# Layer 1 attention: probabilities as the stationary operand, V with a column of ones moving, one normalisation per unit

**Profiler page.** One profiled execution on the slowest core, in us unless ns is written; L12 is line 12 of the kernel. 1 busy time (PEld: TensorE's weight loads), 2 busy tenths in 40 slices (PEclk: granted clock), 3 DMA queues, 4 the chain that ended last, 5 costly groups with the idle time before them and its releaser, 6 DMA issues. The chain is left out here.

```text
span 156.3 us, 3533 instructions; the slowest of 8 cores (152.5 to 156.3 us)
## 1 busy us (share of the span) xinstructions
PE 136.3 (87%) x1204; PEld 109.6 (70%) x1204; DVE 96.7 (62%) x278; ACT 109.3 (70%) x333; POOL 20.0 (13%) x40
## 2 busy tenths in 40 slices
PE   7199789999999999999999997869888667999863
PEld 6167376789887798798889887647765555766752
DVE  0275639989899569986789426776753334344230
ACT  3137654899987979689989671788998146787602
POOL 3130393000001000200000312100021100200020
PEclk9999987999999999999999999999999997555999
DMA  4899999910000000000000000000000000000000
GB/s 89 190 295 282 287 303 362 332 42 6 0 0 4 0 0 4 0 2 4 0 4 0 2 0 4 0 0 2 0 4 0 0 4 0 0 0 2 4 2 17
DMA packets 4001, 8.79 MB, mean 56 GB/s; under 512 B 816, under 2 KB 1552, under 8 KB 3856
## 3 DMA queue, kind: packets, MB, share of 16 engines
q1 hardware_dynamic: 3584, 7.88, 16.9%
q0 software_dynamic: 112, 0.39, 1.1%
q10 hardware_dynamic: 288, 0.29, 0.9%
HBM read 8.50 MB, written 0.07 MB: 55 GB/s over the span
## 5 line engine op out<-in xcount | busy, mean ns | idle before, releaser
L819 ACT ACTIVATE probs<-bank,neg_max 128x256 f32<-128x256 f32 x96 | 45.0, 486 | 8.1 <-DVE neg_max L917 6.6
L917 DVE TENSOR_REDUCE neg_max<-bank 128x2 f32<-128x512 f32 x48 | 31.8, 683 | 10.2 <-PE bank L655 7.7
L673 PE MATMUL bank<-ident,probs 128*128 128x128 f32 x192 | 31.5, 299 | 1.4 <-ACT probs L819 1.3
L831 ACT ACTIVATE probsT<-bank 128x512 f32<-128x512 f32 x47 | 28.4, 615 | 3.5 <-PE bank L673 3.4
L673 PEld LDWEIGHTS bank<-ident,probs 128*128 128x128 f32 x192 | 23.6, 153 | 6.7 <-ACT probs L819 3.0
L925 DVE TENSOR_SCALAR probs<-probs,rd 128x256 f32<-128x256 f32 x64 | 21.5, 378 | 1.1
L819 ACT ACTIVATION_READ_ACCUMULATOR probs<-bank,neg_max 128x1 f32 x96 | 20.8, 217 | 0.0
L701 PE MATMUL bank<-probsT,v 128*64 128x128 f32 x256 | 17.5, 279 | 0.0
L466 POOL TENSOR_TENSOR rstd<-ve,half_neg 128x1 f32<-128x1 f32 x10 | 5.7, 576 | 82.3 <-DVE ve L879 82.3
L701 PEld LDWEIGHTS bank<-probsT,v 128*64 128x64 f32 x256 | 13.6, 136 | 2.4 <-issue 1.2
L725 PE MATMUL bank<-wo_s,o_un 128*128 128x128 f32 x80 | 12.7, 289 | 0.0
(11 more groups left out here) (105 smaller groups left out, 221.4 us busy)
## 6 DMA issues: line engine op xcount, KB each, us to landing
wo_s<-in_wo SPq DMA_DIRECT2D x1, 1024.0 KB, 15.4
probsT<-in_wqk_sa SPq DMA_DIRECT2D x3, 256.0 KB, 8.3
wv_sa_s<-in_wv_sa SPq DMA_DIRECT2D x1, 512.0 KB, 9.7
wq_ca_s<-in_wq_ca SPq DMA_DIRECT2D x1, 512.0 KB, 12.6
wo_s<-in_wo SPq DMA_DIRECT2D x1, 512.0 KB, 15.0
vcols<-in_vcols SPq DMA_DIRECT2D x1, 512.0 KB, 16.4
w_0s<-in_w SPq DMA_DIRECT2D x1, 512.0 KB, 16.4
wqk_sa_s<-in_wqk_sa SPq DMA_DIRECT2D x1, 512.0 KB, 17.0
```

The lines of the kernel that those rows point to most:

```text
L673: last = nc.tensor.transpose(t_bank[g % 2][:, kb * 256 + j * P:kb * 256 + (j + 1) * P], probs[:, g % 4, j, kb * P:(kb + 1) * P], ident[:, :])
L819: last = fn(probs[:, g % 4, j, :], score_bank[score_bank_of(g)][:, j * S:(j + 1) * S], ACT.Exp, bias=neg_max[:, g % 4, j:j + 1], accum_out ...
L831: fn(probsT[:, g % 4, :, :].rearrange("p a b -> p (a b)"), t_bank[g % 2][:, :], ACT.Copy).then_inc(t_copied_act, 1)
L917: nc.vector.tensor_reduce(neg_max[:, g % 4, :], scores, AX.X, ALU.max, negate=True).then_inc(max_done, 1)
```

**Old kernel.**

| what | value |
| --- | --- |
| time, median of 3 runs | 159.49 us (158.78 to 159.69) |
| time of the profiled execution | 158.45 us |
| its span, slowest core (core 0) | 156.3 us |
| spans of the eight cores | 152.5 to 156.3 us |
| granted TensorE clock, core 0; core 7; core 3 | 0.945; 0.965; 0.998 |
| busy, core 0: TensorE; VectorE; ScalarE; GpSimd | 136.3; 96.7; 109.3; 20.0 us |
| probsT copies on ScalarE, whole kernel | 47, 28.4 us |
| dummies (56 matmul records, two for each dummy) | 11.3 us |

**Task.**

```python
def _mha(q_in, kv_in, wq, bq, wk, bk, wv, bv, wo, bo):       # layer 1
    q = (q_in @ wq.T + bq).reshape(b, -1, 16, 8).transpose(0, 2, 1, 3)
    k = (kv_in @ wk.T + bk).reshape(b, -1, 16, 8).transpose(0, 2, 1, 3)
    v = (kv_in @ wv.T + bv).reshape(b, -1, 16, 8).transpose(0, 2, 1, 3)
    p = softmax(einsum('bhqd,bhkd->bhqk', q, k) * 8 ** -0.5, axis=-1)
    o = einsum('bhqk,bhkd->bhqd', p, v).transpose(0, 2, 1, 3).reshape(b, -1, 128)
    return o @ wo.T + bo
h = _layernorm(x, ln1_g, ln1_b);  x = x + _mha(h, h, ...)          # unit 4
h = _layernorm(x, ln2_g, ln2_b);  x = x + _mha(h, context, ...)    # unit 5
h = _layernorm(x, ln3_g, ln3_b);  x = x + gelu(h @ w1.T + b1) @ w2.T + b2
```

**Modification.** In layer 1 each head's transposed probabilities (128 keys by 128 queries) become the stationary operand, and V, eight columns of a head with a ninth column of ones, moves. The result has a query per partition and nine columns per head: eight of the output and the row sum. After the last PV of a unit VectorE takes the reciprocals of the 16 sums and multiplies all heads by them (NO), TensorE transposes the result (OT), VectorE copies it, and one product makes the output projection (op). The tasks R and the per-block sums in layer 1 go, and wo1 and vcols shrink from four tiles to one. VectorE takes over probsT copies in units 4 and 5, layer 1 uses three score banks in place of two, the dummies write to a free part of the PV bank, and their number falls from 28 to 23 in the list of TensorE, with other places; the order of some tasks changes on all engines, in layer 0 too.

```diff
-                        else:
-                            for kb in range(TT):
-                                for j in range(4):
-                                    last = mm(pv_bank[SLOT * j:SLOT * (j + 1), 0:P], V1[cross][:, kb, 4 * i + j, :],
-                                              probsT[:, (g + j // 2) % 4, kb, (j % 2) * P:(j % 2 + 1) * P],
-                                              start=(kb == 0), stop=(kb == TT - 1), tile_position=(0, SLOT * j))
...
+                            for j, h in enumerate(heads_of(u, g % BLOCKS)):
                                 for kb in range(TT):
+                                    last = mm(pv_bank[:, h * V_COLS:(h + 1) * V_COLS], probsT[:, g % 4, kb, j * P:(j + 1) * P], V1[cross][:, kb, h, :],
+                                              start=(kb == 0), stop=(kb == TT - 1))
                         last.then_inc(pv_done, 1)
-                    elif kind == "R":
+                        if i == 3:
+                            pv_read = (o_normed, nth(o_normed, "NO", u, 0))
+                    elif kind == "OT":
                         b = side(task)
-                        pe.wait_ge(rd_spread, nth(rd_spread, *task))
-                        nc.tensor.transpose(b[:, 0:P], rd_wide[:, i % 2, :, :].rearrange("p a b -> p (a b)"), ident[:, :]).then_inc(side_ready, 1)
+                        pe.wait_ge(o_normed, nth(o_normed, "NO", u, 0))
+                        nc.tensor.transpose(b[:, 0:P], o_q[:, :, :].rearrange("p a b -> p (a b)"), ident[:, :]).then_inc(side_ready, 1)
+                    elif kind == "op":
...
+                        mm(b[:, 0:D], o_t[:, :], wo1_s[:, UNITS[u][1], :], start=True, stop=True).then_inc(o_part, 1)
...
-                        for k in range(4):
-                            last = mm(b[:, 0:D], vcols[:, i, k, :], wo1_s[:, i, k, :], start=(k == 0), stop=(k == 3))
-                        last.then_inc(side_ready, 1)
+                        mm(b[:, 0:D], vcols[:, i, :], wo1_s[:, i, :], start=True, stop=True).then_inc(side_ready, 1)
...
+                            if u < 4:
+                                last = fn(probs[:, g % 4, j, :], scores, ACT.Exp, bias=neg_max[:, g % 4, j:j + 1], accum_out=den[:, g % 4, j:j + 1])
+                            else:
+                                last = fn(probs[:, g % 4, j, :], scores, ACT.Exp, bias=neg_max[:, g % 4, j:j + 1])
...
+                    elif kind == "NO":
+                        dve.wait_ge(pv_done, nth(pv_done, "PV", u, 3))
+                        out_of_pv = pv_bank[:, 0:HEADS * V_COLS].rearrange("p (h d) -> p h d", h=HEADS)
+                        nc.vector.reciprocal(rd1[:, :], out_of_pv[:, :, 8]).then_inc(rd1_ready, 1)
+                        dve.wait_ge(rd1_ready, nth(rd1_ready, *task))
+                        tt_op(o_q[:, :, :], out_of_pv[:, :, 0:8], rd1[:, :].unsqueeze(2).to_broadcast([P, HEADS, 8]), ALU.mult).then_inc(o_normed, 1)
+                    elif kind == "OT":
+                        dve.wait_ge(side_ready, nth(side_ready, *task))
+                        nc.vector.tensor_copy(o_t[:, :], b[:, 0:P]).then_inc(o_t_ready, 1)
```

More of the change, by code:

```diff
@@ L30 @@
 HEADS = 16
+V_COLS = 9
 HD0 = 64
@@ L69 @@
         T07 T10 o01 o02 PV03 SP12 o03 T12 T11 v10 SP13 PV10 ln10 T13 v13 T14 q20 T15 PV11 SP20 o10 T16 q21 T17 SP21 PV12 o11
[L70 to L75, removed]
+        T20 PV13 SP22 o12 o13 T21 v11 SP23 T22 ln11 PV20 q30 q31 T23 T24 SP30 PV21 T26 T25 o20 SP31 PV22 T27 T30
+        SP32 o21 T31 T32 PV23 SP33 o22 o23 T33 PV30 T34 PV31 T35 T36 ln20 o30 T37 PV32 gate00 PV33 o31
+        o32 o33 up00 down00 ln21 warm00 gate01 up01 down01 k51 ln30 warm00 q41 q40 warm00 warm00 ln31 k40 warm00 k42 k43 SP40
+        k41 v40 SP41 T40 T41 v41 SP42 k50 T42 T43 SP43 PV40 T44 T45 PV41 T46 T47 PV42 PV43 warm00 vbias00 warm00 OT40 v50 op40
+        warm00 warm00 vbias01 ln40 warm00 q50 q51 SP50 SP51 T50 T51 warm00 SP52 PV50 T52 T53 SP53 T54 T55 warm00 PV51 T56 T57
+        PV52 PV53 OT50 op50 ln50 up10 up11 down10
     """,
@@ L79 @@
         PV00 v03 k10 T03 S05 S06 T04 PV01 k12 S07 T05 S10 k11 T06 PV02 k13 S11 T07 S12 PV03 T10 S13 S14 T11 S15 T12 v10 T13
[L80 to L83, removed]
+        PV10 S16 v13 q20 S17 T14 PV11 T15 S20 q21 T16 T17 S21 PV12 S22 S23 PV13 T20 S24 v11 T21 S25 S26 T22 q30 q31 T23 PV20
+        T24 S27 S30 T26 T25 PV21 S31 S32 PV22 T27 T30 S33 S34 S35 PV23 T32 T31 S36 T33 PV30 S37 T34 PV31 T35 T37 T36 PV32
+        gate00 PV33 gate01 k51 q41 q40 k40 k42 k43 S40 k41 S41 v40 S42 T40 S43 T41 S44 v41 T42 S45 S46 S47 T45 k50 T47 v50 q50
+        q51 S50 S51 S52 T51 S53 S54 S55 T53 S56 S57 T56 T57 up10 up11
     """,
@@ L88 @@
         N14 z10 N15 S16 ln10 S17 q20 N16 N17 S20 N20 S21 S22 S23 N21 q21 N22 N23 S24 S25 add10 stat11 N24 z11 ln11 S26 N25 S27
[L89 to L92, removed]
+        N26 q30 S30 N27 S31 q31 S32 N30 S33 N31 N32 S34 scale10 S35 N33 S36 S37 add20 stat20 N34 z20 N35 N36 N37 ln20 add30
+        stat21 up00 z21 ln21 down00 stat30 up01 z30 down01 stat31 ln30 z31 k51 ln31 q41 q40 k40 k42 S40 k43 S41 S42 k41 S43
+        S44 S45 T43 S46 S47 T44 T46 k50 NO40 vbias00 OT40 add40 stat40 vbias01 z40 ln40 q50 S50 S51 q51 S52 S53 T50 S54 S55
+        T52 S56 S57 T54 T55 NO50 OT50 add50 stat50 z50 ln50 down10
     """,
     "pool": """
-        stat00 stat01 z00 z01 wsplit02 wsplit10 wsplit03 wsplit11 stat10 stat11 z10 stat20 z11 z20 stat21 z21 stat30 stat31
-        R40 z31 R41 z30 R42 R43 stat40 R50 z40 R51 R52 R53 stat50 z50
+        stat00 stat01 z00 z01 wsplit02 wsplit10 wsplit03 wsplit11 stat10 stat11 z10 stat20 z20 z11 stat21 stat30 z21 stat31
+        z30 stat40 z40 z31 stat50 z50
     """,
@@ L158, in signals_of @@
         "v": [("side_ready", "pe", 1), ("v_ready", "act", 1)],
-        "R": [("rd_ready", "dve", 1), ("rd_spread", "pool", 1), ("side_ready", "pe", 1), ("r_ready", "act", 1)],
+        "NO": [("rd1_ready", "dve", 1), ("o_normed", "dve", 1)],
+        "OT": [("side_ready", "pe", 1), ("o_t_ready", "dve", 1)],
+        "op": [("o_part", "pe", 1)],
         "o": [("o_part", "pe", 1)],
@@ L187, in release_of @@
     kind, u, _ = task
-    if kind == "o":
+    if kind in ("o", "op"):
         return "x_ready"
@@ L222, in __init__ @@
                 turn, held = 1 - held, None
-        same = [task for task in order["pe"] if task[0] == "PV"]
+        same = [task for task in order["pe"] if task[0] == "PV" and task[1] < 4]
         for n, task in enumerate(same):
@@ L228, in score_bank_of @@
 def score_bank_of(g):
-    return g % SCORE_BANKS if g < 4 * BLOCKS else g % 2
+    return g % SCORE_BANKS
 def scored_before(g):
@@ L240, in block_task @@
     u, b = divmod(g, BLOCKS)
[L241 to L247, removed]
+    return (kind, u, b // 2 if kind == "PV" else b)
 def heads_of(u, b):
@@ L279, in build @@
         wv1 = [sb("wv1_sa_s", [P, P]), sb("wv1_ca_s", [DC, P])]
-        wo1_s = sb("wo1_s", [P, 2, 4, D])
+        wo1_s = sb("wo1_s", [P, 2, D])
         w1_1s = sb("w1_1s", [P, DF])
@@ L284, in build @@
         rows = sb("rows", [P, 6, D])
-        vcols = sb("vcols", [P, 2, 4, P])
+        vcols = sb("vcols", [P, 2, P])
         ident = sb("ident", [P, P])
@@ L310, in build @@
         qk1_lows = sb("qk1_lows", [P, 2, 512])
-        V1 = [sb(f"v1_{c}", [P, TT, HEADS, SLOT]) for c in range(2)]
+        V1 = [sb(f"v1_{c}", [P, TT, HEADS, V_COLS]) for c in range(2)]
         o_un = sb("o_un", [P, 8, P])
-        wk_ca_f = V1[1][0:DC, :, :, :].rearrange("p a b c -> p (a b c)")
         probs = sb("probs", [P, 4, 2, S])
@@ L322, in build @@
         den, rd = sb("den", [P, 4, 2]), sb("rd", [P, 4, 2])
-        rd_wide, r_rows = sb("rd_wide", [P, 2, 4, SLOT]), sb("r_rows", [P, 2, P])
+        rd1, o_q, o_t = sb("rd1", [P, HEADS]), sb("o_q", [P, HEADS, 8]), sb("o_t", [P, P])
         gate = sb("gate", [P, TT, 4, P])
+        wk_ca_f = gate[0:DC, :, :, :].rearrange("p a b c -> p (a b c)")
         hidden = sb("hidden", [P, TT, 4, P])
@@ L459, in _ @@
                 nc.gpsimd.memset(half_neg[:, :], -0.5).then_inc(consts_set, 1)
-                nc.gpsimd.memset(V1[0][:, :, :, :], 0.0).then_inc(consts_set, 1)
-                pool.wait_ge(consts_set, 2)
+                for v1 in V1:
+                    nc.gpsimd.memset(v1[:, :, :, :], 1.0).then_inc(consts_set, 1)
+                pool.wait_ge(consts_set, 3)
                 for task in order["pool"]:
@@ L521, in split_product @@
                     return mm(o, w_l, a_h, start=False, stop=True)
-                blocks_scored = 0
+                pv_read = None
                 for task in order["pe"]:
@@ L528, in _ @@
                         pe.wait_ge(ones_set, 1)
[L529 to L532, removed]
+                        if pv_read is not None:
+                            pe.wait_ge(*pv_read)
+                        mm(pv_bank[:, 3 * P:4 * P], ones[:, 0:P], ones[:, 0:P], start=True, stop=True)
                     elif kind == "ln":
@@ L675, in _ @@
```

(108 more changed lines are left out.)

20 lines of the change are left out of this document (7 added, 13 removed).

**Forecast.** TensorE was to replace ScalarE as the limit, with extra PV cost about equal to TensorE's savings; 3.2 us won less 2 lost gave a 1.2 us gain, so 158.3 us, range 155.8 to 161.2.

**After the run.** Run time went up by 14.6%.

The kernel after the change takes 183.22 us (median of 4 runs, 182.25 to 185.44), the kernel before 159.59 us (4 runs, 158.78 to 159.82). The ratio is 1.1461, 95% interval 1.139 to 1.1532: 23.6 us slower. The profiled execution took 185.44 us, with spans of 169.8 to 183.6 us and mean granted clocks of 0.796 to 0.866 on the eight cores, where the kernel before had 0.945 to 1.000. That execution counts as a slow one, and so do all five of the later experiment with 9 columns and half of the keys, so the stages read from the first and the median of the second (169.86 us) compare only roughly with the rest.

A forecast was written before the change was run, and what follows sets the result against it.

The forecast's parts named there:

- Its opening: Layer 1: ScalarE, busy 10.64 of 11 us, loses 4 to 6 us of some 13 us; TensorE becomes the limit.
- I estimate 1.2 us: Layer 1 PV task of 16 records: bounded by 0.64 and 2.3 us, put at 1.2, +0.55 us for each of eight.
- what the rest drops: TensorE: four 0.30 us transposes per unit, three quarters of each bias product, as much output projection, some dummies; about 4.4 us.
- The way to slower: Serial PV records nearer 1.8 us, more cores at half clock: eight tasks cost 5 us more, ending near 162 us; slower 0.30.
- ScalarE's relief: Each attention unit of layer 1: ScalarE loses reciprocal copies, 16 accumulator reads and three or four probsT copies, 4 to 6 us.
- The 1.6 us a unit: Layer 1 attention units under way: about 1.6 us won in each, 3.2 us in the sum.
- a margin of 1.4 us in 11 us of TensorE: Layer 1, 107 to 118 us: TensorE busy 9.64 of 11 us; only this margin can be won at once.
- The longer end of a unit: From PV to last projection: reciprocal, product, transpose, copy and projection replace one 0.29 us product; about 1 us per unit, 2 in all.

**Why the prediction was wrong.**

The prediction was 158.3 us, with a range up to 161.2; the kernel took 183.22 us against 159.59 before. It forecast a small gain where there was a loss of 23.6 us. Its opening, that ScalarE would stop being the limit and TensorE become it, held.

**The main cause.** With probabilities as the stationary operand the layer 1 PV products move 9 columns each behind a load of 128 columns. On the slowest core TensorE is then full of records, 8.00 of 8 us, and the chip still grants it half the clock, 0.50 on all eight cores between 120 and 128 us. Widening nothing but the moving operand, from 9 to 128 columns, brought the clock back to 1.00 in that stretch on all eight cores and the time from 183.22 to 167.86 us: 15.4 of the 23.6 us. The narrow products needn't begin the fall (on two cores, the slowest among them, the clock was at half before the first of them), and they don't always keep it down (on three cores it came back for the last three PV tasks of unit 5); what the experiment shows is that with wide ones the clock returns. The Trainium skill, page "TensorE: Matmul & The Clock Gate", Part 1 on the clock gate, says that a hardware block sets the clock by how busy TensorE has been recently; in this trace the clock stood at 0.50 while TensorE's rows were full, 8.00 of 8 us, and at 1.00 with 9.64 of 11 us in the kernel before.

**The step that failed: "I estimate 1.2 us" for a PV task, 4.4 us in all, about what the rest drops.** The eight records of the bias product gave 2.3 us as the upper bound for 16, and the estimate went towards the lower bound of 0.64 us, as if narrow moving operands made the records short. They don't: a task took 1.81 us to the next work at full clock (113 ns a record) with 9 columns, 1.79 us with 128, and 3.42 us at half clock (213 ns). What the records share is the 128-column load; in the kernel before 16 records took 0.64 us with 32-column loads, four products side by side, and 1.09 us with 64-column loads, two side by side. On the slowest core the eight tasks, all at half clock, come to 27 us, against 5 us for the old ones at 0.64 us each. With the moving operand at 128 columns, leaving out the products of the second 128 keys, half of the records, saved a further 6.8 us (167.86 to 161.09 us). So the serial records are the second cause, in size most of the 8.5 us that the kernel with wide products loses against the 159.34 us of the kernel before in that session. The Trainium skill, on the page "TensorE: Matmul & The Clock Gate", under "LDWEIGHTS (loading the stationary operand)", says that a load's time goes by its columns, P / 1.2 ns; as an estimate from it 128 columns take 107 ns and 16 records 1.7 us. The trace is near that at full clock (113 ns a record) and not at half, where it shows 213 ns.

**The clock as a condition.** The way to slower was named: serial records near 1.8 us and more cores at half clock, ending near 162 us. Both came true, and the price was 21 us short. It charged eight tasks 0.6 us more each, the serial price at full clock; at half clock a task takes 3.42 us, 2.2 us above the 1.2 us allowed, 18 us for eight, and the transposes between them take 1.95 us in place of 1.07. On the slowest core TensorE was busy 8.00 of 8 us meanwhile, so little of it was hidden. In the kernel before, half clock for 14 us cost core 0 only some 2 us in unit 5 (25.07 us against 22.75 us on core 3, at full clock); TensorE had room there, busy 16.4 of 23 us on core 3 between 121 and 144 us.

**ScalarE's relief.** The forecast was 4 to 6 us less for ScalarE in each of the two units, 8 to 12 us in all. It went from 109.3 to 102.0 us busy, 7.3 us, and stopped being the limit. That didn't show in the time: ScalarE then waited 20.5 us for TensorE ahead of its probsT copies. The 1.6 us a unit that the forecast counted as won, from a margin of 1.4 us in 11 us of TensorE, wasn't won either: on the slowest core unit 4 took 14.0 us and unit 5 9.4 us longer.

**The longer end of a unit, put at 1 us each.** Right in kind, too small: from the last PV to the addition to x it took 4.1 us in unit 4 and 2.6 us in unit 5 on the slowest core, against 1.0 us each before, so 4.7 us more in place of 2. Two dummies and a bias product stand in front of the transpose in unit 4 and took 1.4 us, a length that half clock had stretched; with the moving operand widened and the clock full there, the two ends took 2.9 and 2.1 us.

**Dummies.** The kernel before with its dummies after the first layer 1 attention cut from 17 to 7 took 160.67 us, ratio 1.0117 (1.0074 to 1.016). There the fewer dummies cost about 1.3 us, mostly in the last MLP (6.86 us in place of 5.70, and 7.26 us in the kernel after); they are not the main cause.

**What stays open.** Also with 128 moving columns the clock is at half for some 10 us ahead of the first PV task of unit 4 on core 0 (0.54 between 106 and 116 us), for less or not at all on the other cores, and on all eight cores for some microseconds up to and during the first PV task of unit 5. Which part of the new order or of the missing dummies brings that about, and how much of the 8.5 us that the wide products still lose is due to it, wasn't isolated: with half of the records left out the kernel is 1.75 us slower than before (161.09 against 159.34 us), but still has eight serial records in each task. How few moving columns keep the clock down wasn't measured either; 9 and 128 are the only widths run.

**What to carry to other kernels.**

Don't price a product by its moving columns alone: when the stationary operand has 128 columns and the moving one nine, it costs as much here as with 128 moving columns, and packing four narrow stationary operands side by side can be three times cheaper (0.64 against 1.95 us here). Before a rewrite thins out what TensorE streams, count what half clock would do to every serial stretch around it, loads included; rows of TensorE that were full (8.00 of 8 us) stood beside a clock of 0.50 here. A cheap test is to widen the moving operand over columns that nobody reads: if the granted clock rises and the time falls, it was the clock.

**What the runs showed that was not expected.**

- A 9-column and a 128-column product behind a 128-column float32 load take the same time at full clock, 1.95 us for 16 records.
- Products bound by such a load follow the granted clock: 113 ns a record at 1.00, 213 ns at 0.50.
- Work that keeps TensorE's rows at 8.00 of 8 us can leave the clock at 0.50, and the same records with fourteen times the moving columns raise it to 1.00: more columns moved, 15.4 us less time.
- On core 7 the clock was full when the 9-column products began in unit 4 and at half before the second task ended, with TensorE busy 8.00 of 8 us between 112 and 120 us. In unit 5 of the same core it came back before the second task and stayed full over 48 such records.
- With 9 columns and half the records the clock came back on most cores, so the width of the moving operand alone doesn't decide it.
